# A graph network on one core: sampled targets in the preparation, and neighbour sums kept in PSUM

### What is the reference?

```python
deg = jnp.clip(segment_sum(ones, dst, num_segments=N), 1.0)[:, None]
h = x @ W_in + b_in                                   # 128 -> 256
for l in range(3):
    agg = segment_sum(h[src], dst, num_segments=N) / deg
    logits = concatenate([h, agg], -1) @ router_W[l] + router_b[l]
    vals, idx = top_k(logits, 2)
    gate_dense = zeros_like(logits).at[rows, idx].set(softmax(vals))
    weak = relu(einsum('nh,ehf->nef', agg, weak_W[l]) + weak_b[l])        # 4 of 256 -> 256
    sh = relu(einsum('nh,ehf->nef', agg, strong_W1[l]) + strong_b1[l])    # 4 of 256 -> 512
    strong = einsum('nef,efh->neh', sh, strong_W2[l]) + strong_b2[l]      # 4 of 512 -> 256
    moe = einsum('ne,neh->nh', gate_dense, concatenate([weak, strong], 1))
    h = h + sigmoid(h @ conf_W[l] + conf_b[l]) * moe
# then x = layernorm(x + h @ W_out + b_out), two GAT layers over the same edges, layernorm
```

### Which lines change?

The preparation no longer counts every edge. It reads each 128th target (832 of them, 64 rows of 13), counts those, and so learns for each node which row of 128 targets holds its first edge. GpSimd gathers that row for each of the 49 groups, VectorE counts the targets in it that are smaller than the node, and the degree is the difference to the next node's offset. The first state (x @ W_in) is computed in batches of four groups, seven batches ahead of the sort and the rest behind it, and is stored by batch. The splitting of the weak biases moves from GpSimd to VectorE.

In the layers the four running slot sums move from SBUF to two PSUM banks (`ps_run`), and the tree of adds at their end becomes one reduction with stride. So do the adds of the four weak experts. The weak experts keep one PSUM bank in place of two; each half of them is computed at its own place in TensorE's order. The transposes of the state share one bank, and the last weak group of a team moves into the next step.

```diff
+SROWS = 64
+SCOLS = ET // SROWS
+DCHUNK = 13
+EARLY_X = 6
...
         ps_w1 = [bank("ps_w1a"), bank("ps_w1b")]
-        ps_weak = [bank("ps_weak_a"), bank("ps_weak_b")]
+        ps_run = ctx.enter_context(nc.psum_tensor("ps_run", [P, SLOTS * H], F32))
+        ps_weak = [bank("ps_weak"), ps_run[:, 2 * H:4 * H]]
         ps_gate = bank("ps_gate")
         ps_moe = bank("ps_moe")
         ps_tr = bank("ps_tr")
-        ps_sum = bank("ps_sum")
+        ps_sum = ps_run[:, 0:2 * H]
         ps_mo = [ps_gate, ps_moe]
         ps_team = [ps_tr, ps_sum]
...
-            sp.dma_start(dst_i[:], dst.rearrange("(p t) -> p t", p=P)).then_inc(s_ints, 16)
+            with nc.allow_non_contiguous_dma(reason="each 128th of the targets"):
+                sp.dma_start(sample, dst.rearrange("(p t e) -> p t e", t=SCOLS, e=P)[:, :, 0]).then_inc(s_ints, 16)
...
+            pool.wait_ge(s_rows, 1)
+            for g in range(GROUPS):
+                pool.indirect_dma_start(out=dst_rows[:, g, :].bitcast(I32), out_offset=None, in_=dst.rearrange("(a e) -> a e", e=P),
+                                        in_offset=bass.IndirectOffsetOnAxis(ap=row_at[:, g:g + 1], axis=0)).then_inc(row_landed[g // DCHUNK], 16)
+
+            for c, landed in enumerate(row_landed):
+                pool.wait_ge(landed, 16 * min(DCHUNK, GROUPS - c * DCHUNK))
...
+            nc.vector.tensor_tensor(lo1h, iota_b[0:SROWS, :].unsqueeze(1).to_broadcast([SROWS, SCOLS, P]),
+                                    lo_b.unsqueeze(2).to_broadcast([SROWS, SCOLS, P]), ALU.is_equal)
+            nc.vector.tensor_tensor(hi1h, iota_b[0:SROWS, 0:GROUPS].unsqueeze(1).to_broadcast([SROWS, SCOLS, GROUPS]),
+                                    hi_b.unsqueeze(2).to_broadcast([SROWS, SCOLS, GROUPS]), ALU.is_equal).then_inc(s_1h, 1)
...
+            nc.vector.tensor_scalar(row_f, ps_tr[:, P:P + GROUPS], -1.0, 0.0, ALU.add, ALU.max)
+            dve.drain()
+            nc.vector.tensor_copy(row_at, row_f)
+            dve.drain().then_inc(s_rows, 1)
+            for c, landed in enumerate(row_landed):
+                those = slice(c * DCHUNK, min(c * DCHUNK + DCHUNK, GROUPS))
+                count = min(DCHUNK, GROUPS - c * DCHUNK)
+                dve.wait_ge(landed, 16 * count)
+                nc.vector.tensor_tensor(dst_rows[:, those, :], dst_rows[:, those, :].bitcast(I32),
+                                        meta[:, those, 0].unsqueeze(2).to_broadcast([P, count, P]), ALU.is_lt)
+                dve.drain()
+                nc.vector.tensor_reduce(in_row[:, those], dst_rows[:, those, :], AX.X, ALU.add)
+            dve.drain()
+            nc.vector.scalar_tensor_tensor(off_n, row_f, float(P), in_row, ALU.mult, ALU.add)
+            dve.drain().then_inc(s_first, 1)
+            nc.vector.memset(slots_sb, DUMMY)
+            dve.wait_ge(s_next, 1)
+            nc.vector.tensor_tensor(deg_n, ps_tr[:, 0:GROUPS], off_n, ALU.subtract)
...
                 first, last = all_of * r + c0, all_of * r + c1
-                wide_s = wide.rearrange("p (s n) -> p s n", n=H)
-                nc.vector.tensor_scalar(from_cur[:], before_cut[:, bass.ds(g, 1), :].rearrange("p a s -> p (a s)"), -1.0, 1.0, ALU.mult, ALU.add)
+                sums = ps_run[:].rearrange("p (s n) -> p s n", n=H)
                 dve.drain()
                 dve.wait_ge(arrived, first + (r + 2))
-                nc.vector.tensor_tensor(wide_s, rows(first), from_cur[:].unsqueeze(2).to_broadcast([P, SLOTS, H]), ALU.mult).then_inc(ring_free, 1)
+                for b in range(SLOTS):
+                    taken = nc.vector.tensor_scalar(sums[:, b, :], slot(first, b), chosen(from_slot, g, b), None, ALU.mult)
+                taken.then_inc(ring_free, 1)
                 with dve.Fori(first + 1, last) as u:
                     dve.drain()
                     dve.wait_ge(arrived, u + (r + 2))
-                    nc.vector.tensor_tensor(wide_s, wide_s, rows(u), ALU.add).then_inc(ring_free, 1)
+                    nc.vector.tensor_tensor(ps_run[:], rows(u), ps_run[:], ALU.add).then_inc(ring_free, 1)
                 dve.drain()
                 dve.wait_ge(arrived, last + (r + 2))
                 for b in range(SLOTS):
-                    nc.vector.scalar_tensor_tensor(wide_s[:, b, :], ring[:, bass.ds((last % UNITS) * SLOTS + b, 1), :].rearrange("p s n -> p (s n)"),
-                                                   before_cut[:, bass.ds(g + 1, 1), b:b + 1].rearrange("p a s -> p (a s)"), wide_s[:, b, :],
-                                                   ALU.mult, ALU.add)
-                dve.drain()
-                nc.vector.tensor_tensor(wide[:, 0:2 * H], wide[:, 0:2 * H], wide[:, 2 * H:4 * H], ALU.add)
-                dve.drain()
-                nc.vector.scalar_tensor_tensor(part[:], h_res[:, bass.ds(g, 1), :].rearrange("p a n -> p (a n)"), self_on[:, bass.ds(g, 1)],
-                                               wide[:, 0:H], ALU.mult, ALU.add)
-                dve.drain()
-                nc.vector.tensor_tensor(part[:], part[:], wide[:, H:2 * H], ALU.add)
+                    nc.vector.scalar_tensor_tensor(sums[:, b, :], slot(last, b), chosen(before_cut, g + 1, b), sums[:, b, :], ALU.mult, ALU.add)
+                dve.drain()
+                nc.vector.scalar_tensor_tensor(sums[:, 0, :], h_res[:, bass.ds(g, 1), :].rearrange("p a n -> p (a n)"), self_on[:, bass.ds(g, 1)],
+                                               sums[:, 0, :], ALU.mult, ALU.add)
+                dve.drain()
+                nc.vector.tensor_reduce(part[:], ps_run[:].rearrange("p (s n) -> p n s", n=H), AX.X, ALU.add)
...
-                experts = weak[j % 2][:].rearrange("p e n -> p (e n)")
-                nc.vector.tensor_tensor(experts[:, 0:2 * H], experts[:, 0:2 * H], experts[:, 2 * H:4 * H], ALU.add)
-                dve.drain()
-                nc.vector.tensor_tensor(part[:], experts[:, 0:H], experts[:, H:2 * H], ALU.add).then_inc(weak_added, 1 if size == TEAM else TEAM)
+                nc.vector.tensor_reduce(part[:], weak[j % 2][:].rearrange("p e n -> p n e"), AX.X, ALU.add).then_inc(weak_added, 1 if size == TEAM else TEAM)
...
-            def weak_experts(r, q, size, j):
+            def weak_experts(r, q, size, j, x):
 
                 n = q + r * BATCHES
-                for x in range(2):
-                    w(pe, weak_copied, n * 8 + (2 * j + x - 1 if size == TEAM else 0))
-                    mm(ps_weak[x][:], even_rows[:], wk_parts[:, r, x * 512:(x + 1) * 512], start=True, stop=False)
-                    for k in range(2):
-                        last = mm(ps_weak[x][:], agg_team_t[:, k, j * P:(j + 1) * P], wk_w[:, k, x * 512:(x + 1) * 512], start=False, stop=k == 1)
-                    last.then_inc(weak_ready, 1 if size == TEAM else TEAM)
-
-            def second(r, q, size, s):
+                w(pe, weak_copied, n * 8 + (2 * j + x if size == TEAM else TEAM * x))
+                mm(ps_weak[0][:], even_rows[:], wk_parts[:, r, x * 512:(x + 1) * 512], start=True, stop=False)
+                for k in range(2):
+                    last = mm(ps_weak[0][:], agg_team_t[:, k, j * P:(j + 1) * P], wk_w[:, k, x * 512:(x + 1) * 512], start=False, stop=k == 1)
+                last.then_inc(weak_ready, 1 if size == TEAM else TEAM)
+
...
-                        second(r, q - 1, TEAM, NS - 1)
+                        second(r, q - 1, TEAM, NS - 1, (0,))
+                        weak_experts(r, q - 1, TEAM, 3, 1)
+                        second(r, q - 1, TEAM, NS - 1, (1,))
                     turn_agg(r, q, size)
                     router(r, q, size)
                     strong_first(r, q, size, 0)
                     turn_logits(r, q, size)
-                    weak_experts(r, q, size, 0)
-                    for s in range(1, NS):
-                        strong_first(r, q, size, s)
-                        if s == NS - 1 and after:
-                            if tail and r == LAYERS - 1:
-                                pe.wait_ge(z_ready, q)
-                            turn_h(r, q + 1, after)
-                        second(r, q, size, s - 1)
-                        if tail and r == LAYERS - 1 and s == 2:
-                            project(q - 1, TEAM)
-                        if s < size:
-                            weak_experts(r, q, size, s)
-                        if tail and r == LAYERS - 1 and s == 1:
-                            turn_state(r, q, q - 1, TEAM)
-
-                turn_h(r, 0, TEAM)
+                    weak_experts(r, q, size, 0, 0)
+                    strong_first(r, q, size, 1)
+                    second(r, q, size, 0)
+                    weak_experts(r, q, size, 0, 1)
+                    if leaving:
+                        turn_state(r, q, q - 1, TEAM, 0)
+                    strong_first(r, q, size, 2)
+                    if size > 1:
+                        weak_experts(r, q, size, 1, 0)
+                    second(r, q, size, 1)
+                    if size > 1:
```

(166 more changed lines are left out.)

234 lines of the change are left out of this document (108 added, 126 removed).

### What does the profiler show before the change?

How to read it: one execution, slowest core, us unless ns; L and a number is a source line. 1 busy time by engine, 2 the same in 40 slices (tenths; PEclk the granted TensorE clock), 3 DMA queues, 4 the chain that set the end, 5 groups by cost and what they waited for, 6 DMA issues and landing times. The chain is left out here.

```text
span 7677.1 us, 64409 instructions
## 1 busy us (share of the span) xinstructions
PE 3490.1 (45%) x12430; PEld 2027.6 (26%) x12430; DVE 3765.4 (49%) x7774; ACT 1251.4 (16%) x2983; POOL 4629.3 (60%) x4485
## 2 busy tenths in 40 slices
PE   5405787787477787856778887500000000000000
PEld 2302344454244444433444454400000000000000
DVE  8513444443244444523444444255666646666664
ACT  1001222232122222211222222200000000000000
POOL 4256666766466766646666666356566565656555
PEclk9756898898688898977888998755555555555555
DMA  1022322222222222222222222012111111211111
GB/s 42 17 86 83 85 82 80 85 75 80 90 83 74 85 82 75 82 89 81 82 79 71 76 82 68 25 44 47 42 45 46 43 49 43 45 44 45 45 44 39
DMA packets 245993, 491.59 MB, mean 64 GB/s; under 512 B 113431, under 2 KB 129998, under 8 KB 245790
## 3 DMA queue, kind: packets, MB, share of 16 engines
q0 software_dynamic: 182864, 460.49, 21.4%
q1 hardware_dynamic: 63060, 30.30, 1.5%
HBM read 459.42 MB, written 31.05 MB: 64 GB/s over the span
## 5 line engine op out<-in xcount | busy, mean ns | idle before, releaser
L513 POOL DMA_INDIRECT ring<-hidden_tab,stage x2400 | 2594.8, 1081 | 1417.1 <-issue 614.8
L513 POOL DMA_INDIRECT ring<-gat_tab,stage x1600 | 1510.6, 944 | 999.7 <-DVE strong L1005 536.3
L777 DVE TENSOR_TENSOR x_res<-x_res,ring 128x1024 f32<-128x1024 f32 x450 | 551.6, 1226 | 487.2 <-issue 414.9
L1467 PE MATMUL ps_w1a<-agg_team_t,wbuf 128*128 128x512 f32 (+1 forms) x1248 | 628.3, 626 | 323.0 <-ACT strong L1181 222.0
L1011 DVE TENSOR_REDUCE gacc<-strong 128x132 f32<-128x1188 f32 x296 | 666.4, 2251 | 7.3
L1467 PE MATMUL ps_w1b<-agg_team_t,wbuf 128*128 128x512 f32 (+1 forms) x1248 | 598.9, 601 | 91.5 <-issue 70.6
L1490 PE MATMUL ps_gate<-wbuf,strong 128*128 128x256 f32 x2400 | 570.4, 382 | 27.4 <-issue 27.4
L1490 PE MATMUL ps_moe<-wbuf,strong 128*128 128x256 f32 x2304 | 551.4, 384 | 43.0 <-issue 42.6
L1490 PEld LDWEIGHTS ps_gate<-wbuf,strong 128*128 128x128 f32 x2400 | 436.0, 192 | 133.7 <-issue 70.1
L1490 PEld LDWEIGHTS ps_moe<-wbuf,strong 128*128 128x128 f32 x2304 | 420.3, 192 | 125.3 <-issue 47.5
L1467 PEld LDWEIGHTS ps_w1a<-agg_team_t,wbuf 128*128 128x128 f32 x1248 | 244.4, 206 | 656.8 <-issue 406.5
(11 more groups left out here) (313 smaller groups left out, 4986.2 us busy)
## 6 DMA issues: line engine op xcount, KB each, us to landing
ring<-hidden_tab,stage POOLq DMA_INDIRECT x2400
ring<-gat_tab,stage POOLq DMA_INDIRECT x1600
hidden_tab<-h_res SPq DMA_DIRECT2D x49, 128.0 KB, 1.7
wbuf<-in_L_gnn_strong_W SPq DMA_DIRECT2D x6, 1024.0 KB, 8.6
wbuf<-in_L_gnn_strong_W SPq DMA_DIRECT2D x12, 512.0 KB, 10.7
stage<-slot_tab SPq DMA_DIRECT2D x250, 8.0 KB
wbuf<-in_L_gnn_weak_W SPq DMA_DIRECT2D x6, 512.0 KB, 6.7
slot_tab<-wbuf SPq DMA_DIRECT2D x1, 1584.0 KB, 5.9
```

The source lines that it names most:

```text
L513: return pool.indirect_dma_start(out=ring[:, b, 0:width], out_offset=None, in_=table, in_offset=bass.IndirectOffsetOnAxis(ap=stage[:, b * ...
L777: nc.vector.tensor_tensor(wide_s, wide_s, rows(u), ALU.add).then_inc(ring_free, 1)
L1467: last = mm(ps_w1[c % 2][:, 0:size * P], w1_w[:, k, s, c * P:(c + 1) * P], agg_team_t[:, k, 0:size * P], start=k == 0, stop=k == 1)
```

### What were the times without the change?

| | us |
|---|---|
| median of 3 runs | 7649.3 (7626.57 to 7736.97) |
| profiled execution, its own time | 7678.64 |
| its span | 7677.1 |
| GpSimd busy | 4629.3 (60%) |
| VectorE busy | 3765.4 (49%) |
| TensorE matmul busy | 3490.1 (45%) |
| ScalarE busy | 1251.4 (16%) |

### What was predicted before the run?

Preparation and layers run in sequence and both carry the end; in the layers GpSimd is a limit, but not the only one. 7649 − 165 (preparation) − 140 (layers, net) gives about 7340 us, range 7180 to 7490 us.

### Did it help?

Run time went up by 8.9%.

The changed kernel takes 8353.48 us (median of 10 runs, 8327.62 to 8396.36) against 7674.53 us before (median of 10). The ratio is 1.0885, with a 95% interval of 1.0847 to 1.0924: slower by 8.9%, where 4% faster was forecast.

The account below looks back on a forecast made before the run.

Parts of the forecast that it names:

- With sums in PSUM a gather takes 0.95 us, 330 us less for GpSimd: Layers: each gather falls from 1081 to 944 ns, over 2400 gathers 330 us of GpSimd.
- 60% of it comes through, 200 us: Layers: of the 330 us saved on GpSimd, about 60% shortens the kernel, 200 us, as GpSimd is not the only limit.
- Preparation, 165 us: Preparation: counting 13 columns instead of 832 lets GpSimd's scatters start near 135 to 150 us, gaining about 165 us.
- The two strided reductions, 1.9 us each, 0.7 us more than the adds, some 200 us of VectorE: Layers: reductions replacing pairs of adds, twice in each of 147 groups, cost VectorE some 200 us, 60 counted as time.
- The way named as the strongest to end slower: Layers: strided reductions of 3 us or more and slow PSUM access make VectorE lead, adding 350 us; slower overall: 0.02.
- The single bank for the weak experts, some 20 us, hidden by the new order: Layers: one PSUM bank for weak experts costs TensorE short waits, some 20 us, which its new order hides.

### Why was the prediction wrong?

**The main cause.** The faster gathers made the layers slower. As long as VectorE added two operands from SBUF, a gather beside it took 1.25 us on GpSimd and not 0.95, and that contention spaced the gathers out. With the running sums in PSUM it was gone: the mean of a gather fell from 1081 to 968 ns and the mean from start to start from 1.393 to 1.286 us, and 1353 of the 2400 gathers, not 197, stood in runs of 16 or more without a break. Beside such streaks VectorE and TensorE start single instructions 1.4 to 3.5 us apart, ScalarE in one stretch 9 us apart, mostly with nothing visible that they wait for. The number that shows the cause: a memset of 64 columns on GpSimd after each gather, with one wait per four gathers and all else left as changed, brought the kernel from 8353 to 7184 us, from 1.0885 to 0.9403 of the kernel before, each measured against it on its own chip. Memsets of 1 column, of 64 columns and twice 50 columns gave 1.0214, 0.9403 and 0.9499.

**"With sums in PSUM a gather takes 0.95 us, 330 us less for GpSimd."** Nearly right as an observation: 968 ns each, 271 us less.

**"60% of it comes through, 200 us."** This step failed, and with the wrong sign. It took a faster GpSimd as a gain or as nothing. The engine had been held back, and the prediction asked only who waits for it, not what its full pace does to the others; that effect stood in no term of its sum. The layers took 846 us more (5049.2 for 4203.0 us between the first and the last gather). With the aggregation alone put back as it was, its sums in SBUF, the kernel took 7648.57 us, 705 us less.

**Preparation, 165 us.** Right within the noise. The layers' first gather started 132 us earlier, and the new preparation alone, with the layers of before, took 7503.68 us against 7670.54, 167 us less (119 to 229 by the interval). GpSimd's scatters started at 162.77 us; 135 to 150 had been named.

**The two strided reductions, 1.9 us each, 0.7 us more than the adds, some 200 us of VectorE.** Right in length for the weak experts, which are read from SBUF: 1919 ns for 1024 elements, 0.80 us more than the 695 + 426 ns of their two adds. Wrong for the running sums: the same shape and stride read from PSUM took 1225 ns, 0.1 us more than the 693 + 426 ns of the two adds that it replaced. VectorE was busy 174 us longer in the layers (1958.91 us for 1784.93), near the 200, but partly by luck: 111 us come from the weak experts, 16 from the running sums, and 46 from a term that the sum left out, the first unit of a group, now scaled slot by slot in four operations of 481 ns. The way named as the strongest to end slower, a VectorE that leads every step through its reductions, did not happen: it was busy 39% of the layers' time, against 42% before, and with the 64-column memsets the layers took 3862.7 us with the same VectorE work.

**The single bank for the weak experts, some 20 us, hidden by the new order.** Not settled in size. With the sums in SBUF, a second bank for the weak halves made 62 us by the medians (7586.42 for 7648.57) and 34 by the ratios, with overlapping intervals, so 20 is not excluded. New order and weak reductions together account for the 83 us between that and the 7503.68 of the new preparation alone: small beside 846, but not hidden. Adding the weak experts one place later on VectorE gave 169 us back (8184.25) and moved the waits to the strong results; with the sums back in SBUF VectorE still waited 804.1 us for the weak results. So most of its 895.2 us of waiting there was a symptom.

**What stays open.** What resource the streaks take is not shown. It is not the bytes: with half of them in each gather the ratio was still 1.0696, and in the slow stretch from 926 to 945 us the 16 DMA engines were busy 37% of the time. The pattern, one instruction at a time on several engines at once, looks like a supply of instructions that falls behind; but the trace records no packet on its instruction queues between 780 and 2030 us of the changed kernel, a time that holds this stretch, so this part is argued and has the record against it as far as that goes. The Trainium skill, page "Runtime: NRT & Kernel Launch", section "Instruction fetch mechanics", says that each engine streams its instructions in blocks through a DMA queue of its own, mostly hidden, and that a taken branch whose target is not already held forces a fetch before execution goes on. The layers are loops, so the slow mode may be such fetches queueing behind the gathers; no run here shows it.

Nor is it shown which part of the spacing helps. One longer gap per four gathers (1.86 us, the others left at 1.26) gave 1.0214; 1.91 and 1.29 us gave 0.9403. By the mean from start to start alone, 1.418 us with the sums in PSUM was slower than 1.391 us with them in SBUF, so a smaller cost of the sums in PSUM themselves is possible. And the memsets were not tried with the sums in SBUF. The kernel before has intervals of 1.4 to 3.5 us between single instructions too, 154 for the 233 of the changed kernel, and the 64-column memsets gave back 1186.5 us of the layers, more than the 846 that they had lost. So the memsets may well help without the sums in PSUM, and the 0.9403 does not tell how much of the loss the streaks alone had made.

### What carries over to other kernels?

Before removing contention, ask what it was holding back: an engine that issues DMAs may be doing its neighbours a service by being slow. When several engines show long idle times that end on nothing visible, line them up with the streaks of gathers, and space the gathers by one small operation each before redesigning anything; here that was worth 14% of the changed kernel and left it 6% faster than the one before. Try more than one size: the width of the memset alone, 1 column or 64, moved the ratio from 1.0214 to 0.9403. Run each part of a stacked change alone: the preparation's 167 us were hidden under the loss.

### What did the runs show of the hardware?

- The intervals between single instructions beside the streaks of gathers come in steps of 0.7 us. Of 88 on TensorE in the changed kernel 85 were within 0.06 us of 1.4, 2.1, 2.8 or 3.5 us, and so were all 100 in the kernel before. That looks like turns of 0.7 us shared by the engines that wait, which is my reading and not shown.
- A tensor_tensor of f32 with both inputs in SBUF stretched a gather's time on GpSimd from 0.95 to 1.25 us (to 1.50 or more in some cases); with one input in PSUM the gather kept 0.95 beside it. Of 280 gathers of the kernel before that ran mostly beside the add of ring and sums in SBUF, 253 took over 1.15 us; of 399 beside the same add with the sums in PSUM, none did. The Trainium skill, page "SBUF — State Buffer", section "Who interferes with whom", says that a VectorE instruction with two SBUF inputs contends with a GpSimd instruction that reads SBUF, and that one with at most one SBUF input does not, outside the modes that use two ports. The adds agree. A scalar_tensor_tensor with two inputs in SBUF stretched the gather much less, to 1.01 us in the median.
- A reduction of 128x1024 f32 to 128x256 with stride took 1919 ns from SBUF and 1225 ns from PSUM.
- On GpSimd a drain after each gather left 2.4 us of idle time before the next; a wait for a memset's semaphore left a gap of 0.79 us, against 0.16 us where there was no wait.
- TensorE's granted clock in the layers went with its idle time: mean 0.85 of full speed before, 0.80 in the changed kernel, 0.89 with the 64-column memsets, while it was busy 74%, 65% and 78% of the time. Of its two levels, 1.2 and 2.4 GHz, it held the upper one longest where it idled least.
